# A six-layer attention and FFN kernel: casts, norm refinement and FFN normalisation moved between VectorE, ScalarE and GpSimd

### Which function is being tuned?

```python
def attn_layer(x, Wqkv, qs, ksc, Wo):
    q, k, v = split_heads(x @ Wqkv)
    q = l2norm(q) * qs                  # t / max(norm(t), 1e-12)
    k = l2norm(k) * ksc
    q = q * cos * scale + rotate_half(q) * sin * scale
    k = k * cos / scale + rotate_half(k) * sin / scale
    return local_attention(q, k, v) @ Wo

def ffn_layer(x, g, bln, W1, b1, W2, b2):
    mu = x.mean(-1, keepdims=True)
    var = ((x - mu) ** 2).mean(-1, keepdims=True)
    xn = (x - mu) / jnp.sqrt(var + 1e-05) * g + bln
    a, gate = jnp.split(xn @ W1 + b1, 2, -1)
    return a * gelu(gate) @ W2 + b2

for i in range(6):
    x = attn_layer(shift_tokens(x), ...) + x
    x = ffn_layer(shift_tokens(x), ...) + x
```

### What was edited?

The cast of the shifted tile goes to ACT and its remainder to POOL. The guard becomes a reduction by maximum over pairs, the second element of a pair being the constant 1e-24. The refinement goes to POOL in four steps of plain tensor_tensor, with its scale factors in the first guess (a bias) and in the rotary tables (a factor of 0.5). In the FFN normalisation POOL multiplies by the reciprocal deviation, ACT applies gain and bias and makes the cast, and POOL takes the remainder; the copy of the layer's parameters goes to ACT.

```diff
 # tables, on DVE
-last = nc.vector.tensor_tensor(tab[...], base[...], s.to_broadcast([P, 2, HD]), ALU.mult)
+last = nc.vector.scalar_tensor_tensor(tab[...], base[...], 0.5, s.to_broadcast([P, 2, HD]), ALU.mult, ALU.mult)
 # tiles
-ss = sbuf(ctx, "ss", [P, 2, 2 * HEADS])
+ss = sbuf(ctx, "ss", [P, 2, 2 * HEADS, 2])        # [..., 1] holds 1e-24
+xn = sbuf(ctx, "xn", [P, GTOK])
 # ACT
+def shift_hi(buf, n):
+    nc.scalar.copy(samples(xs_hi[:, buf, :]), tile_of(n)[:, :, 0:SEQ]).then_inc(xs_hi_done, 1)
+def next_shift(it, j):
+    if j > 0 and has_ffn(it):
+        key = ("down", 3, 0)
+        act.wait_ge(a_free[a_ring.bank(key)], a_ring.nth(key, it - 1))
+    shift_hi((j + 1) % 2, it * GT + j + 1)
+def take_parameters(it):
+    key = ("down", 3, 0)
+    act.wait_ge(a_free[a_ring.bank(key)], a_ring.nth(key, it - 1))
+    nc.scalar.copy(lp[:, :].unsqueeze(1), par[:, bass.ds(layer_of(it - 1), 1), :]).then_inc(lp_done, 1)
+def normalized(it):
+    act.wait_ge(lp_done, it)
+    act.wait_ge(xg_done, it)
+    nc.scalar.activation(xn[:, :], xg[:, :], ACT.Identity, bias=lp[:, PB:PB + 1],
+                         scale=lp[:, PG:PG + 1]).then_inc(xn_made, 1)
+    act.wait_ge(xn_made, it)
+    nc.scalar.copy(xn_hi[:, :], xn[:, :]).then_inc(xn_hi_done, 1)
-    nc.scalar.activation(y0[...], lns[:, :], ACT.Exp, scale=-0.5)
+    nc.scalar.activation(y0[...], lns[:, :], ACT.Exp, bias=up[:, :], scale=-0.5)
 # ACT's turn, for c in range(4), after square(it, j, c)
+    if c == 0 and has_front(it):
+        next_shift(it, j)
+    if j == 2 and c == 0 and has_ffn(it):
+        take_parameters(it)
     if has_cd(it, j):
         take_qkT(it, j, c)
+    if j == 3 and c == 0 and has_ffn(it):
+        normalized(it)
 # POOL
+def shift_lo(buf, n):
+    pool.wait_ge(xs_hi_done, known(n + 1))
+    nc.gpsimd.tensor_tensor(samples(xs_lo[:, buf, :]), tile_of(n)[:, :, 0:SEQ],
+                            samples(xs_hi[:, buf, :].bitcast(F32)), ALU.subtract).then_inc(xs_ready, 1)
+def refine_norms(it, j):
+    n = it * GT + j
+    pool.wait_ge(y0_done, known(n + 1))
+    nc.gpsimd.tensor_tensor(nt_a[:, :], y0[:, j % 2, :], y0[:, j % 2, :], ALU.mult).then_inc(pool_norm, 1)
+    pool.wait_ge(pool_norm, known(n * 3 + 1))
+    nc.gpsimd.tensor_tensor(nt_b[:, :], nt_a[:, :], ssc[:, j % 2, :], ALU.mult).then_inc(pool_norm, 1)
+    pool.wait_ge(pool_norm, known(n * 3 + 2))
+    nc.gpsimd.tensor_tensor(nt_c[:, :], three[:, :], nt_b[:, :], ALU.subtract).then_inc(pool_norm, 1)
+    pool.wait_ge(pool_norm, known(n * 3 + 3))
+    nc.gpsimd.tensor_tensor(rn[:, j % 2, :], nt_c[:, :], y0[:, j % 2, :], ALU.mult).then_inc(rn_done, 1)
+def divide_deviation(it):
+    pool.wait_ge(rstd_done, it)
+    nc.gpsimd.tensor_tensor(xg[:, :], xc[:, :], rstd[:, :], ALU.mult).then_inc(xg_done, 1)
+def normalized_low(it):
+    pool.wait_ge(xn_hi_done, it)
+    nc.gpsimd.tensor_tensor(xn_lo[:, :], xn[:, :], xn_hi[:, :].bitcast(F32), ALU.subtract).then_inc(xn_done, 1)
 # POOL's turn
+    if has_front(it):
+        shift_lo((j + 1) % 2, n + 1)
+    if j == 3 and has_ffn(it):
+        normalized_low(it)
     ...                              # rotary additions of q and k
+    refine_norms(it, j)
     ...                              # q and k multiplied by rn
+    if j == 2 and has_ffn(it):
+        divide_deviation(it)
     ...                              # p_sb multiplied by rinv
 # DVE: the guard
-    dve.wait_ge(dve_norm, known(n * 3 + 1))
-    nc.vector.tensor_scalar(ssc[:, j % 2, :], ss[:, j % 2, :], 1e-24, None, ALU.max).then_inc(sums_done, 1)
+    dve.wait_ge(dve_norm, known(n + 1))
+    nc.vector.tensor_reduce(ssc[:, j % 2, :], ss[:, j % 2, :, :], AX_X, ALU.max).then_inc(sums_done, 1)
 # DVE's turn: removed
-    take_group(it)                   # j == 2: waits, and the copy of lp
-    normalized_low(it)               # j == 3
-    shift_hi((j + 1) % 2, tile_of(n + 1))
-    shift_lo((j + 1) % 2, tile_of(n + 1), n + 1)
-    refine_norms(it, j)
-    normalize_group(it)              # j == 2
```

More of the change, by code:

```diff
@@ L17 @@
+import math
 from contextlib import ExitStack, nullcontext
@@ L137, in nth @@
             return sum(has_use(k, 0) for k in upto)
-        if isinstance(it, int):
+        if isinstance(it, int) and it == TURNS:
             return first + (TURNS - 1) * len(here) + sum(has_use(k, it) for k in upto)
@@ L237, in tables @@
                 s = scl[:, bass.ds(layer, 1), qk, :]
-                last = nc.vector.tensor_tensor(tab[:, 2 * qk:2 * qk + 2, :], base[:, 2 * qk:2 * qk + 2, :],
-                                               s.to_broadcast([P, 2, HD]), ALU.mult)
+                last = nc.vector.scalar_tensor_tensor(tab[:, 2 * qk:2 * qk + 2, :], base[:, 2 * qk:2 * qk + 2, :],
+                                                      0.5, s.to_broadcast([P, 2, HD]), ALU.mult, ALU.mult)
             last.then_inc(tab_done, 1)
@@ L609, in build @@
         nt_b = sbuf(ctx, "nt_b", [P, 2 * HEADS])
+        nt_c = sbuf(ctx, "nt_c", [P, 2 * HEADS])
         rn = sbuf(ctx, "rn", [P, 2, 2 * HEADS])
@@ L632, in build @@
         eps = sbuf(ctx, "eps", [P, 1])
+        up = sbuf(ctx, "up", [P, 1])
+        three = sbuf(ctx, "three", [P, 2 * HEADS])
+        xn = sbuf(ctx, "xn", [P, GTOK])
         a_ring, x_ring = Ring(4, a_ring_keys()), Ring(2, x_ring_keys())
@@ L638, in build, with samples, tile_of, group_of @@
         X0, S0 = 4, 6
+        def samples(t):
+            return t.rearrange("p (b s) -> p b s", s=SEQ)
+        def tile_of(n):
+            return x[:, bass.ds((n & (TOK // TILE - 1)) * TB, TB), :]
+        def group_of(it):
+            return x[:, bass.ds(((it - 1) & (GROUPS - 1)) * GB, GB), :]
         zeroed, pads_zeroed = sem("zeroed"), sem("pads_zeroed")
@@ L657, in build @@
         res_done = sem("res_done")
-        dve_norm = sem("dve_norm")
+        dve_norm, pool_norm = sem("dve_norm"), sem("pool_norm")
         dve_soft = sem("dve_soft")
@@ L664, in build @@
         rstd_done = sem("rstd_done")
-        xg_done, xn_hi_done, xn_done = sem("xg_done"), sem("xn_hi_done"), sem("xn_done")
+        xg_done, xn_made, xn_hi_done, xn_done = sem("xg_done"), sem("xn_made"), sem("xn_hi_done"), sem("xn_done")
         with nc.Block() as block:
@@ L888, in take_qkT @@
                     nc.scalar.copy((qT, kT)[f // 2][:, pairs, :], src).then_inc(x_free[b], 1)
+                def shift_hi(buf, n):
[8 more added lines that the diff above has]
+                    act.wait_ge(a_free[a_ring.bank(key)], a_ring.nth(key, it - 1))
+                    nc.scalar.copy(lp[:, :].unsqueeze(1),
+                                   par[:, bass.ds(layer_of(it - 1), 1), :]).then_inc(lp_done, 1)
+                def normalized(it):
[5 more added lines that the diff above has]
+                    nc.scalar.copy(xn_hi[:, :], xn[:, :]).then_inc(xn_hi_done, 1)
                 def guess_norms(it, j):
@@ L895, in guess_norms @@
                     act.wait_ge(act_norm, known(n + 1))
-                    nc.scalar.activation(y0[:, j % 2, :], lns[:, :], ACT.Exp, scale=-0.5).then_inc(y0_done, 1)
+                    nc.scalar.activation(y0[:, j % 2, :], lns[:, :], ACT.Exp, bias=up[:, :],
+                                         scale=-0.5).then_inc(y0_done, 1)
                 def take_oT(it, j, halves):
@@ L968, in _ @@
                 act.wait_ge(zeroed, 1)
+                shift_hi(0, 0)
                 turn(0)
@@ L975, in _ @@
             def _(pool):
+                def shift_lo(buf, n):
[17 more added lines that the diff above has]
+                    pool.wait_ge(xn_hi_done, it)
+                    nc.gpsimd.tensor_tensor(xn_lo[:, :], xn[:, :], xn_hi[:, :].bitcast(F32),
+                                            ALU.subtract).then_inc(xn_done, 1)
                 def swapped_add(it, j, qk):
@@ L1011, in _ @@
                 nc.gpsimd.memset(bd[:, :, :], 0.0).then_inc(pads_zeroed, 1)
+                shift_lo(0, 0)
                 turn(0)
@@ L1018, in _ @@
             def _(dve):
[L1019 to L1030, removed]
                 def split_w1(it):
@@ L1035, in split_w1 @@
                                             ALU.subtract).then_inc(w1_lo_done, 1)
[L1037 to L1041, removed]
                 def transpose_p(it, j):
@@ L1066, in sum_squares @@
                     return nc.vector.tensor_reduce(
-                        ss[:, j % 2, HEADS * qk:HEADS * (qk + 1)],
+                        ss[:, j % 2, HEADS * qk:HEADS * (qk + 1), 0],
                         sq[:, 2 * qk:2 * qk + 2, :].rearrange("p c (h e) -> p (c h) e", e=HD), AX_X, ALU.add)
@@ L1115, in add_attention, with centre @@
                     last.then_inc(x_free[b], 1)
-                def take_group(it):
+                def centre(it):
                     for key in (("wo", 0, 0), ("wo", 1, 0)):
                         dve.wait_ge(x_free[x_ring.bank(key)], x_ring.nth(key, it))
[L1121 to L1138, removed]
+                    b = x_ring.bank(("mean", 2, 0))
```

(20 more changed lines are left out.)

### What does the profiler show before the change?

The page is one execution under the profiler, slowest core; times in us unless marked ns, Lnnn a source line. Parts: engine busy times, 40 slices in busy tenths (PEclk is TensorE's granted clock), DMA queues, the critical chain, the costliest instruction groups (busy, mean ns, idle before and its releaser), DMA issues. The chain is left out here.

```text
span 3504.5 us, 110995 instructions
## 1 busy us (share of the span) xinstructions
PE 3051.1 (87%) x43488; PEld 2356.3 (67%) x43488; DVE 3090.2 (88%) x5343; ACT 2367.5 (68%) x4346; POOL 2023.4 (58%) x1429
## 2 busy tenths in 40 slices
PE   8999788888888888888888888888888888888886
PEld 6777566666666666666666666666666666666664
DVE  6666898999998999999999989989989999999995
ACT  4444576776776776777767777767767777677774
POOL 2222565665665665666656666666666666666662
PEclk9999799999999999999999999999999999999998
DMA  3000000000000000000000000000000000000000
GB/s 107 0 0 0 23 1 2 1 1 2 31 1 2 1 1 1 31 0 1 1 1 1 31 1 1 1 1 7 25 1 1 2 1 7 4 1 1 2 1 25
DMA packets 8836, 28.23 MB, mean 8 GB/s; under 512 B 1310, under 2 KB 3100, under 8 KB 7708
## 3 DMA queue, kind: packets, MB, share of 16 engines
q1 hardware_dynamic: 8172, 24.23, 2.0%
q10 hardware_dynamic: 432, 0.26, 0.0%
HBM read 22.39 MB, written 2.10 MB: 7 GB/s over the span
## 5 line engine op out<-in xcount | busy, mean ns | idle before, releaser
L983 POOL TENSOR_TENSOR rcos<-rcos,rsin 128x512 f32<-128x512 f32 x768 | 987.8, 1308 | 736.2 <-DVE rsin L1059 736.2
L1002 POOL TENSOR_TENSOR rcos<-rcos,rn 128x1024 f32<-128x1024 f32 x384 | 748.0, 1969 | 311.2 <-DVE rn L1087 311.2
L860 ACT ACTIVATE sq<-psum 128x512 f32<-128x512 f32 x768 | 458.8, 597 | 266.8 <-PE psum L698 238.2
L1059 DVE TENSOR_TENSOR rcos<-psum,tab 128x512 f32<-128x512 f32 x768 | 524.0, 682 | 93.2 <-ACT sq L860 88.5
L696 PE MATMUL psum<-wqkv_hi,xs_hi 128*128 128x512 f32 x1152 | 542.3, 471 | 55.8 <-issue 40.8
L711 PE MATMUL psum<-ident_sb,rcos 128*128 128x128 f32 x3072 | 473.5, 277 | 111.0 <-DVE x L1114 80.4
L711 PEld LDWEIGHTS psum<-ident_sb,rcos 128*128 128x128 f32 x3072 | 373.8, 141 | 260.8 <-DVE x L1114 103.2
L1059 DVE TENSOR_TENSOR rsin<-psum,tab 128x512 f32<-128x512 f32 x768 | 521.9, 680 | 0.0
L749 PE MATMUL psum<-bd,v_sb 128*64 128x128 f32 x6144 | 393.3, 278 | 118.8 <-ACT bd L870 101.8
L870 ACT COPY bd<-pT 32x512 f32<-32x512 f32 x768 | 470.9, 613 | 13.3 <-DVE pT L1048 6.0
L765 PEld LDWEIGHTS psum<-oT,wout_sb 128*128 128x128 f32 x3072 | 362.6, 192 | 166.9 <-ACT oT L902 145.1
(11 more groups left out here) (115 smaller groups left out, 5341.2 us busy)
## 6 DMA issues: line engine op xcount, KB each, us to landing
wqkv_sb<-wqkv_dram SPq DMA_DIRECT2D x6, 1536.0 KB, 7.5
wout_sb<-wout_dram SPq DMA_DIRECT2D x6, 512.0 KB, 3.8
out_dram<-xin SPq DMA_DIRECT2D x8, 256.0 KB, 2.0
w_sb<-w_dram SPq DMA_DIRECT2D x6, 341.0 KB, 7.7
xin<-xT_in_dram SPq DMA_DIRECT2D x1, 1792.0 KB, 9.8
w_raw<-wi_dram SPq DMA_DIRECT2D x5, 256.0 KB, 2.6
w_raw<-wo_dram SPq DMA_DIRECT2D x5, 256.0 KB, 2.9
w_sb<-w_dram SPq DMA_DIRECT2D x6, 128.0 KB
```

The source lines that it names most:

```text
L860: nc.scalar.activation(sq[:, c, :], psum[:, b, :], ACT.Square).then_inc(sq_done, 1)
L983: last = nc.gpsimd.tensor_tensor(c[:, :, own], c[:, :, own], s[:, :, other], ALU.add)
L1002: nc.gpsimd.tensor_tensor(t, t, rn[:, j % 2, HEADS * qk:HEADS * (qk + 1)].unsqueeze(2).to_broadcast([P, HEADS, HD]), ALU.mult).then_inc(re ...
L1059: last = nc.vector.tensor_tensor(dst.rearrange("p (h e) -> p h e", e=HD), src, tab[:, t:t + 1, :].to_broadcast([P, 8, HD]), ALU.mult)
```

### How fast was the old version?

| what | value |
|---|---|
| time, median of 3 runs (lowest to highest) | 3515.28 us (3515.05 to 3520.2) |
| the profiled execution: its own time / its span | 3506.28 us / 3504.5 us |
| busy over the span: PE, DVE, ACT, POOL | 3051.1 (87%), 3090.2 (88%), 2367.5 (68%), 2023.4 (58%) us |
| DVE L1081 and L1084, two of three refinement steps, 192 each | 35.5 and 36.9 us |
| DVE L1121, copy of the layer's parameters, 48 | 43.6 us, mean 908 ns |
| DVE L1136, remainder of the normalised group, 48 | 35.7 us, mean 744 ns |
| DVE L508, a maximum over 128x48 elements | mean 208 ns |
| start of DVE L1128 in two turns that follow each other | 2008.55 and 2071.36 us |
| POOL's waits for DVE rsin L1059 / for DVE rn L1087 | 736.2 / 311.2 us in total |

### What did the forecast say?

VectorE was taken as the bound, 58.0 us of a 62.8 us turn; then TensorE's 54.8 plus 2.5 of waits made 57.3, a gain of 5.5 a turn, 264 us in all: predicted 3,250 us, between 3,150 and 3,370.

### Faster or slower?

The kernel needs nearly the same time, 0.23% less.

| | before | changed |
|---|---|---|
| median, 14 runs each (lowest to highest) | 3518.22 us (3510.41 to 3521.78) | 3508.93 us (3504.0 to 3517.19) |
| ratio, changed to before, 95% interval | | 0.9977 (0.9968 to 0.9986) |
| span of the profiled execution | 3504.5 us | 3502.2 us |

What follows compares the result with a forecast made beforehand.

Steps and rivals of the forecast that it cites:

- What VectorE loses: VectorE over the run: 637 us off, 40 us back for the pairwise maximum, net 600 us, 12.4 a turn, to 45.6.
- all of it stood on the bounding queue: VectorE, taken as setting the layer stage's pace: all the work removed was said to lie on its queue, net 600 us.
- The next limit: TensorE in a turn of four tiles: its 54.8 us cap the gain at 8.0 us a turn, 384 us.
- 2.5 us of waits: Third and fourth tile of a turn: ScalarE and GpSimd wait for each other, allowed 2.5 us, giving 57.3 us a turn.
- The length of a turn: Layer stage: one turn of four tiles takes 62.8 us, 48 turns in about 3,015 us.
- GpSimd's and ScalarE's new work: Work moved onto them: GpSimd gains 6.5 us a turn, to 46; ScalarE about 2.5 us, to 47.4.
- The rival with 1 us a step: GpSimd's small steps cost 1 us, not 0.2: 59 us a turn plus 5 of waits, near 3,580 us; slower 0.02.
- The chain in tile 3: Third and fourth tile: ScalarE waits for GpSimd's division, then GpSimd for ScalarE's cast, within 2.5 us a turn.

### Why was the prediction wrong?

**Main cause.** VectorE was the busiest engine, but the work taken off it was not what a tile waited for. In a plain tile (the second of a turn, without FFN work), between the guard that keeps the sums of squares from falling below 1e-24 and the residual addition, VectorE's work (cast, remainder, refinement, maximum, subtraction: 3.7 us) ran beside a chain of the same 3.7 us through other engines: ScalarE's logarithm, exponential and two copies, and TensorE's output projection, which the addition needs. With the work gone the addition waited instead. VectorE's busy time fell by 529 us and its three largest waits grew by 527; the wait for the output projection alone went from 29.5 to 358.1 us. A plain tile took 13.23 us before and 13.24 after. Putting 182.7 us of unneeded reductions into that gap left the time at 3507.97 us. Moving the refinement of the norms gained nothing either: where GpSimd had waited 1.04 us for VectorE's refinement, four steps of its own now take 1.32 us, in the same place of a ring through all four engines, which used up the 0.2 us that this ring had to spare.

Point by point:

- **What VectorE loses.** Forecast: 600 us net, all of it on the bounding queue. The size was about right (529 in the busy time). The step "all of it stood on the bounding queue" failed. That VectorE hardly idled showed that it was one limit; it did not show that the next one was far. Two rings of dependences (each leads from an instruction through other engines back to the same one a tile later) were 0.1 and 0.2 us shorter than VectorE's work in a plain tile: with refinement left out this tile came down only from 13.23 to 13.11 us, and there the chain through the output projection held it. Changing nothing but the order of two operations on VectorE then brought it to 12.59 us.
- **The next limit.** Forecast: TensorE's busy time of 54.8 us a turn caps the gain, and 2.5 us of waits are added. As a cap it was not broken, but it was not the nearest. Of a changed turn of 64.4 us TensorE is busy 56.0 (435.02 of 500), so 8.4 us are waits and gaps, not 2.5: the mis-sized term. Leaving out a third of the qkv matmuls, 5.6 us a turn, did not shorten the kernel; it took 3561 us, with 137 us more of gaps behind the loading of instructions (430 packets of them instead of 224) and 40 us more missing from full clock, so the gain of less work on TensorE alone is not shown. The Trainium skill, Perfetto Trace Analysis, in its opening note on judging how close a kernel is to roofline, calls matmul busy time a bad metric because matmuls are pipelined; this case shows only that the busy share did not tell how near the limit was: the same matmuls fill 435 of 500 us in the changed kernel and 448 in one that takes 3394 us.
- **The length of a turn.** Forecast: 62.8 us, from one pair of rows. The mean over eight turns was 64.66. In about every second turn TensorE stands up to 2.1 us at the head of the loop with no wait for another engine (40.8 us in all before, 28.6 after; the gaps over 1 us there end 1.7 to 1.9 us after a packet of instructions has landed), and layer changes add more. With TensorE's busy share of such a turn, 56.4 us, and the same 2.5 us, the forecast gain would be 5.7 us a turn instead of 5.5, so it hardly depends on this term.
- **GpSimd's and ScalarE's new work.** Forecast: 6.5 and 2.5 us more a turn, to 46 and 47.4. Measured: 350.5 and 105.2 us more over the run, 7.3 and 2.2 a turn, to 47.3 and 48.1. This was sized about right, but each small step came 0.33 us after the last (0.25 of work), not 0.2, and that counts in the ring and not in the load. The rival with 1 us a step did not occur.
- **The chain in tile 3.** Forecast: ScalarE waits for GpSimd's division (the multiplication by the reciprocal deviation in the FFN normalisation), inside the 2.5 us allowed. The mechanism was there. ScalarE waited 1.87 us and worked 1.4 us ahead of the second square of the projected q and k, for which the rotary products wait, and the turn's last tile, from its first square of q and k to the next tile's, grew from 23.10 to 24.15 us on average while the third shrank from 15.04 to 14.04. That these nearly cancel is why neither half shows in the total. With refinement left out, the division came sooner, its wait fell from 88.8 to 29.9 us, the step from the third tile's maximum to the last one's fell from 18.3 or 19.2 to 16.8 us and the kernel took 3410 us (ratio 0.971). Most of that gain arose here, not in the plain tiles. With the FFN normalisation alone put back on VectorE the kernel took 3502 us: VectorE then held the residual addition back and TensorE waited 94.7 us for the PSUM bank that it frees.
- **The clock.** Not forecast. The 2.0 us in which TensorE waits for ScalarE in the last tile is in some turns followed by about 3.5 us at half clock. The step from the third tile's maximum of the scores to the last one's is then about 19.2 us (19 of 47 turns) instead of 18.3 (28 turns); before, it was 18.5 in all of them. Over 2 us windows from 460 to 3520 us, windows under 0.97 of full clock number 25 before and 92 after; summing what is missing from full clock gives 20 and 61 us. The kernel with refinement left out and normalisation on VectorE has 28 such windows. At 0.9 us in 19 turns about 17 us went at that step; how much of the 41 us reached the end was not isolated.

What stays open: which ring holds a turn's third and fourth tiles once the refinement is gone, how much of the lower clock reached the end, and why the kernel with fewer matmuls loads its instructions more often.

### What carries over to other kernels?

An engine that is 92% busy is a limit, but before pricing work taken off it, delete that work from the timeline and ask what the next instruction on that engine would then have waited for: if it needs another engine's result that lands at the same moment, there is little or nothing to gain. In a software pipeline with fixed order on each engine, walk each ring (who releases whom until the same instruction again) and compare its length with the busy sum; here three limits lay within 2% of each other. Work that is moved should leave the ring, not change engine within it, and reordering can be worth more than moving: swapping two operations in a variant of the kernel, the one without refinement, gave 33 us, moving 529 us of work gave 8.

### What did the runs show of the hardware?

**VectorE's casts end with GpSimd's instruction.** Before the change, the cast of a 128x128 tile took about 0.21 us in half of its places, where it began within 0.05 us of the end of a GpSimd instruction, and 0.82 to 1.09 us in the other half, where it began well inside one. Of these 93 long casts of the layers each ended 0.07 to 0.10 us after GpSimd's instruction. GpSimd before, beside a cast that ran from 2053.86 to 2054.94 us:

```profile
2052.36 2.49 POOL L983 TENSOR_TENSOR rcos<-rcos,rsin 128x512 f32<-128x512 f32 x2 [1.58 <-DVE rsin L1059]
```

It ends at 2054.85, and the cast 0.09 us later; in another turn the ends are 1074.77 and 1074.86. The guard as a tensor_scalar took 0.22 to 0.98 us, mean 0.586; as a maximum over pairs 0.22, mean 0.220. The Trainium skill, SBUF — State Buffer, section Who interferes with whom, says that a DVE instruction in a 2-port mode (copies, casts and tensor_scalar can be) and a GpSimd instruction lock one shared pair of ports against each other for a whole instruction, and that tensor_reduce on trn2 never contends; the trace agrees, with these numbers. The same section says that a DVE instruction with two SBUF inputs contends with a GpSimd one that reads SBUF: the remainder of the qkv weights (both inputs in SBUF, 36 instructions) rose from 686 to 1166 ns on average once GpSimd was busier, but that of the FFN weights (both in SBUF too, 6 instructions) fell from 1462 to 870 ns; their neighbours were not looked at one by one, so no run here shows this. That the change took these operations off VectorE was no help in a plain tile, since they stood beside the chain that the addition waits for.

**The granted clock fell behind some gaps of 2 us.** TensorE after, in 2 us windows; it waits for ScalarE from 1041.3 to 1043.3 us:

```profile
1042.00:1044.00 2.00, 0.69 (x5) 0.69 (x6) 1.19 (x2) 2.00 (x5) 1.39 (x2) 1.00 0.00 0
1044.00:1046.00 2.00, 2.00 (x6) 1.43 (x5) 2.00 (x4) 1.69 (x4) 1.82 (x2) 0.55 0.00 0
1046.00:1048.00 2.00, 2.00 (x7) 1.58 (x7) 2.00 (x4) 1.73 (x2) 0.94 (x2) 0.60 0.00 0
1048.00:1050.00 2.00, 2.00 (x11) 1.51 (x10) 1.82 (x4) 1.98 (x4) 2.00 (x2) 1.00 0.00 0
```

The granted clock falls from 2.4 to 1.2 GHz behind the gap, for some 3.5 us, and a 512-column matmul takes 0.63 us there instead of 0.39. The same gap in another turn (2009.4 to 2011.4 us) is followed by matmuls of 0.39 to 0.40 us, so it does not always fall.

**Fewer matmuls, slower.** With a third of the qkv matmuls left out, windows below 0.97 of full clock rose from 92 to 155 TensorE's gaps without a wait for another engine from some 36 to 175 us, the packets on the queue of instructions from 224 to 430, and the kernel took 3561 us instead of 3509. All 95 gaps over 1 us end 1.2 to 1.9 us after such a packet has landed. A cheaper stage on an engine that others wait for is not sure to save its own time.
